# Four 64x64 tiles for the feature products, retrieval's sums two batches behind, and a Newton root on GpSimd

## Chip, cores and metric

One core of a Trainium2 chip. The metric is the device time of one execution in microseconds (us). The kernel is written in Bass: each engine (TensorE, VectorE, ScalarE, GpSimd, SyncE) has its own program, and engines wait for each other on counting semaphores.

## What is computed

The reference, cut. `x` is 16 batches of 64 channels by 128 steps by 64 variables; tokenizing makes 16 x 512 tokens of 64 features.

```python
h = tokens(x) @ W.T                        # patches of 16, stride 8, rfft, 64 features
xn = layernorm(h)
keys, queries, values = xn @ Wk, xn @ Wq, xn @ Wv
alr = sigmoid(xn @ Wlr + blr) * 0.1
lmm(Ws, bs, x): for i in 0, 1: x = x + silu(x @ Ws[i] + bs[i])
gWs, gbs = grad(sum(mean((lmm(Ws, bs, keys) - values) ** 2) * alr))
nWs, nbs = adamw_step(Ws, gWs), adamw_step(bs, gbs)   # p * (1 - LR WD) - LR g / (|g| + eps)
h = h + lmm(nWs, nbs, queries)
n2 = layernorm(h)
z = relu(n2 @ Wi.T + bi)
for l in 0, 1: z = relu(z @ Ws_l.T + routed expert + biases + z)
out = h + z @ Wo.T + bo
```

All products are to hold f32 precision.

## The kernel before

The work is a line of stages, each over the 16 batches of 1024 tokens' worth of columns (a batch is a [128, 512] tile: two halves of 64 features by 512 tokens).

**Tokenize** (L365 on TensorE, L634, L838, L1136): 12 f32 products per batch with the folded weights (L376 to L380, L405), the sum `h_new`, a turn into rows (L388), the norm on VectorE and ScalarE (L847 to L868), a turn back (L395). ScalarE copies the turned bank into `x_hi` (L646) and VectorE subtracts it from the bank into `x_lo` (L873): two parts in the reduced-precision type fp32r whose sum is the value.

**Learn** (`learn`, L423, L681, L905, L1154), in a round i: TensorE makes z (`z_w`, the product Wk W0), K and, a batch behind, V. `product` (L344) does each in three fp32r passes of 128x128 block-diagonal weights over 512 columns. ScalarE makes silu(z) and the derivative (L688 to L693), VectorE adds (L914, `y1k`), TensorE makes the second layer (L455), ScalarE its tanh and silu (L704 to L710), GpSimd and VectorE the error (L1161, L918 to L924). TensorE turns y1k, dz0 and dz1 into rows (L442, L449, L477), which ScalarE and VectorE copy (L715, L698, L937), and sums the weight gradients over them (L464, L466: pairs in the upper and lower 64 partitions of one bank). L481 takes the error back through the second layer. Batches i, i - 1 and i - 2 are in work at once. In each engine's program the order of these instructions is fixed; L698 (`dz0_rows`, batch i - 2) stands fourth on ScalarE, behind L688, L691 and L693 of batch i, and L464 behind L455 on TensorE and waits for L698 (`dz0_in_rows`).

**Update** (L494 to L506, L951 to L979): the gradients are turned and multiplied with Wk, VectorE makes the step in a chain of small instructions (L958 to L968), and TensorE multiplies the new W0 with Wq; VectorE splits that into `r_w`.

**Retrieve** (L509 to L553, L724 to L770, L981 to L1047, L1174 to L1198): for batch i TensorE makes z (`r_w`) and q (`q_w`) in three passes each, ScalarE silu (L728), VectorE the middle sum y1 (L987), TensorE the second layer (L523), ScalarE silu (L734), GpSimd adds h (L1178), VectorE sums both (L994). On VectorE the order is `middle(i)`, `retrieved(i - 1)`, then a part of the second norm of finished pairs of batches: sums, centring, sum of squares, scaling. The root of the first pair is ScalarE's (L751), whose table is another than silu's. TensorE turns pairs back (L531) and turns the normed rows (L543). From batch 11 on, GpSimd also adds the shared and the routed expert's weights (L1183).

**Experts** (L579, L772, L1049, L1205): four groups per batch with their own weights; input product in fp32r by 64-row halves (L592), two layers (L558), output (L574), residual, store.

## Time and profile before

| | us |
|---|---|
| median of 3 runs | 432.19 (431.99 to 437.67) |
| the profiled execution | 432.02 |
| its span, first to last instruction | 430.1 |
| busy: TensorE, VectorE, ScalarE, GpSimd | 397.1, 280.2, 241.3, 172.9 |

Stages start at about 9 (tokenize), 137 (learn), 253 (update), 259 (retrieve) and 309 us (experts). A busy TensorE is not TensorE at its peak: records of matmuls overlap, since each lasts from its first column to the landing of its last. An f32 matmul is two passes (two records), an fp32r one and a turn one.

### The profile page before, as it was taken

How to read it: one execution, taken by the hardware profiler on the slowest of the kernel's cores; microseconds unless marked ns; L12 is line 12 of the kernel's file. 1: busy time of each engine (PE TensorE's matmuls, PEld its weight loads, DVE VectorE, ACT ScalarE, POOL GpSimd, SP SyncE). 2: the span in 40 equal slices, each digit the busy share in tenths (PEclk: the TensorE clock that was granted, in tenths of full speed). 3: DMA queues.
4: the chain of work that ended last, by engine and by line, in shares of the span. 5: the costliest groups of instructions: out<-in, count | busy, mean ns of one | idle time of the engine just before them, and what ended most of it. 6: DMA issues, size and time to landing. Idle time of an engine off the chain costs nothing.

```text
span 430.1 us, 7294 instructions
## 1 busy us (share of the span) xinstructions
PE 397.1 (92%) x2221; PEld 266.3 (62%) x2221; DVE 280.2 (65%) x440; ACT 241.3 (56%) x436; POOL 172.9 (40%) x240
## 2 busy tenths in 40 slices
PE   5999999999998699999999868996878999999995
PEld 4455555555554467677677645654557878787785
DVE  1256565665666598888888945666787877877332
ACT  2154343443444878778788504684676565656541
POOL 1412212113112243543543602443797568666640
PEclk9999999999999699999999999998999999999997
DMA  8976767767730000000000000320000010110101
GB/s 337 401 302 246 267 269 276 273 241 286 277 110 0 0 2 2 1 0 0 0 0 0 2 0 0 105 82 24 2 1 26 24 52 24 50 50 27 49 37 62
DMA packets 7513, 42.02 MB, mean 98 GB/s; under 512 B 834, under 2 KB 834, under 8 KB 3010
## 3 DMA queue, kind: packets, MB, share of 16 engines
q1 hardware_dynamic: 7490, 41.74, 25.5%
q8 instruction: 11, 0.18, 0.2%
q14 instruction: 12, 0.10, 0.1%
HBM read 37.54 MB, written 4.19 MB: 97 GB/s over the span
## 4 chain that ended last, share of the span: by engine, by line
PE 77%; issue 7%; DVE 6%; POOL 5%; ACT 2%; DMA 1%; POOLq 1%; ACTq 0%; DVEq 0%
PE bank L405 13%; PE bank L558 13%; PE bank L376 10%; PE bank L574 7%; POOL arena L1178 4%; PE bank L455 3%; PE bank L481 3%; PE bank L592 3%; PE bank L378 3%; PE bank L464 2%; PE bank L347 2%; PE bank L349 2%; PE bank L348 2%; PE bank L477 2%; PE bank L388 2%
## 5 line engine op out<-in xcount | busy, mean ns | idle before, releaser
L1183 POOL TENSOR_TENSOR arena<-hT,W 128x129 f32<-128x129 f32 x128 | 59.5, 496 | 31.1 <-DVE arena L1092 26.3
L558 PE MATMUL bank<-arena 128*128 128x256 f32 x256 | 59.8, 386 | 3.9 <-DVE arena L1057 1.6
L405 PE MATMUL bank<-arena,patch_w 128*128 128x512 f32 x128 | 57.6, 592 | 0.0
L558 PEld LDWEIGHTS bank<-arena 128*128 128x128 f32 x256 | 45.0, 189 | 13.5 <-ACT arena L796 5.0
L1140 POOL COPY hT<-arena 128x512 f32 (+1 forms) x16 | 9.8, 611 | 96.3 <-DVE arena L881 96.3
L376 PE MATMUL bank<-arena,patch_w 128*128 128x512 f32 x96 | 47.5, 603 | 0.8 <-DVE patch_end L834 0.8
L1161 POOL TENSOR_TENSOR arena<-arena 128x512 f32<-128x512 f32 x16 | 20.7, 1291 | 59.8 <-ACT arena L710 59.8
L643 ACT ACTIVATE arena<-arena 128x512 f32<-128x512 f32 x16 | 10.1, 629 | 57.9 <-DVE arena L852 57.9
L796 ACT ACTIVATE arena<-bank,arena 128x256 f32<-128x256 f32 x64 | 26.5, 471 | 27.7 <-PE bank L558 27.7
L405 PEld LDWEIGHTS bank<-arena,patch_w 128*128 128x128 f32 x128 | 23.1, 190 | 23.4 <-issue 23.4
L1178 POOL TENSOR_TENSOR arena<-hT,arena 128x512 f32<-128x512 f32 x16 | 20.7, 1294 | 40.3 <-ACT arena L734 40.3
L574 PEld LDWEIGHTS bank<-W,arena 128*128 128x128 f32 x256 | 30.7, 197 | 4.7 <-issue 3.2
L574 PE MATMUL bank<-W,arena 128*128 128x64 f32 x256 | 32.1, 281 | 1.3 <-issue 1.3
L847 DVE TENSOR_REDUCE stats<-bank 128x8 f32<-128x512 f32 x16 | 11.1, 691 | 28.8 <-PE bank L388 28.8
L1092 DVE TENSOR_SCALAR arena<-bank,arena 128x256 f32<-128x256 f32 x32 | 14.0, 479 | 22.0 <-PE bank L558 21.5
L376 PEld LDWEIGHTS bank<-arena,patch_w 128*128 128x128 f32 x96 | 16.9, 191 | 15.4 <-issue 14.3
L1169 POOL TENSOR_TENSOR arena<-rows,alr 128x520 f32 (+1 forms) x16 | 24.1, 1510 | 0.0
L464 PEld LDWEIGHTS bank<-arena 128*64 128x64 f32 x256 | 16.1, 137 | 12.8 <-issue 12.8
L994 DVE TENSOR_TENSOR arena<-arena 128x512 f32<-128x512 f32 x16 | 12.1, 757 | 15.5 <-POOL arena L1178 15.5
L455 PE MATMUL bank<-arena,W 128*128 128x512 f32 x32 | 17.5, 629 | 3.8 <-DVE arena L914 3.8
L464 PE MATMUL bank<-arena 128*64 128x65 f32 x256 | 18.1, 223 | 1.6 <-ACT arena L698 1.6
L523 PE MATMUL bank<-arena,n_bd 128*128 128x512 f32 x32 | 17.7, 637 | 1.7 <-DVE arena L987 1.5
(178 smaller groups left out, 925.1 us busy)
## 6 DMA issues: line engine op xcount, KB each, us to landing
arena<-x SPq DMA_DIRECT2D x32, 1024.0 KB, 4.8
out<-arena SPq DMA_DIRECT2D x16, 256.0 KB, 2.0
hT<-experts SPq DMA_DIRECT2D x2, 1096.5 KB, 5.2
W<-pack SPq DMA_DIRECT2D x1, 1123.0 KB, 10.0
hT<-tokw SPq DMA_DIRECT2D x1, 580.0 KB, 3.7
route_sb<-route SPq DMA_DIRECT2D x1, 0.2 KB
```

Of the source, the lines that this page charges most:

```text
L376: last = mm(P_ODD[k][:, :], lhs, xm[:, 1, :, t], start=(t == 0), stop=(t == HALF - 2))
L405: last = mm(P_EVEN[:, :], patch_w[:, t, 1:3].rearrange("p a b -> p (a b)"), xm[:, 0, :, t], start=(t == 0), stop=(t == HALF - 1))
L455: mm(A_Z1[:, :], w["w1_bd"], y1k[:, k], start=True, stop=True).then_inc(z1_done, 1)
L464: mm(A_G[0:64, 0:XW], dz0_rows[:, k, t], x_rows[:, k, t], start=first, stop=final, skip_group_check=True)
L523: mm(R_Z1[:, :], n1_bd[:, :], y1[:, i % 2], start=True, stop=True).then_inc(rz1_done, 1)
L558: last = mm(E_H[out_at + g // 2][:, (g % 2) * GC:(g % 2 + 1) * GC], wuse[:, l, n % 2 * GROUPS + g, 0:HID], hid[:, g * GC:(g + 1) * GC], st ...
L574: last = mm(E_O[par][:, m * D:(m + 1) * D], hidF[:, p % 2, NJ * par + m], w["wot"], start=True, stop=True)
L796: f(hid1[:, g * GC:(g + 1) * GC], E_H[second + g // 2][:, (g % 2) * GC:(g % 2 + 1) * GC], ACT.Relu, bias=wuse[:, 0, par * GROUPS + g, HID: ...
L1161: tt(dd[:, k], y1k[:, k], s1[:, k], ALU.add).then_inc(ss_done, 1)
L1169: tt(x_rows[:, other], rows[:, bass.ds((i - 1) * 2 * TILES, 2 * TILES), :], rate, ALU.mult).then_inc(x_scaled, 1)
L1178: tt(hs[:, i % 2], cols(hT, i), p1[:, i % 2], ALU.add).then_inc(hs_done, 1)
L1183: last = tt(wuse[:, l, n % 2 * GROUPS + g], wr[:, l, bass.ds(e, 1)].rearrange("p o n -> p (o n)"), w[("ws0", "ws1")[l]], ALU.add)
```

## The change

- z, K, V and q are made by `part_product`: f32 weights [128, 64] (the matrix twice, one above the other) in place of block-diagonal parts; a call does one half h of the contraction rows, two matmuls with 64 columns of weights over 256 elements each, into half h of the bank's columns. Halves of different products alternate, and the second half of a product waits for the first. `x_hi` and `x_lo` become `xT`; ScalarE's copy is all that makes it. The normed rows are stored in another order, so that a turned batch comes out in the old layout.
- The loop over learn's rounds on TensorE is written out.
- In the update, the absolute value is taken straight from the bank, W0's kept part is multiplied with Wq ahead of time and the step is added on top, and `r_w` is one copy. TensorE multiplies the identity with itself into a bank that nobody reads, 4, 1 and 6 times.
- Retrieval's sums go to `retrieved(i - 2)`, y1 has three buffers. The parts of the second norm move by some batches; the first pair's root is a Newton iteration on GpSimd, spread over batches 7 to 9. GpSimd takes one group's weights of both layers per batch instead of two of one layer.
- Entering the experts, the last second layer stands ahead of the input product, and `sum_pair(2)` is there.

```diff
-            def product(out, weight, i, stop=True):
-                mm(out, weight[1], cols(x_hi, i), start=True, stop=False)
-                mm(out, weight[0], cols(x_lo, i), start=False, stop=False)
-                return mm(out, weight[0], cols(x_hi, i), start=False, stop=stop)
+            def part_product(out, weight, i, h, done):
+                part = slice(D * h, D * h + D)
+                for r in range(2):
+                    last = mm(out[D * r:D * r + D, h * COLS // 2:(h + 1) * COLS // 2], weight[part],
+                              xT[part, bass.ds(i * COLS + r * (COLS // 2), COLS // 2)], start=True, stop=True,
+                              skip_group_check=True)
+                last.then_inc(done, 1)
...
             def learn(i, k):
                 other = 1 - k
                 if real(i):
                     pe.wait_ge(stored, i + 1)
                     if since(i, 1):
                         pe.wait_ge(e0_done, i)
-                    product(A_Z0[:, :], pair_of(z_w), i).then_inc(z0_done, 1)
+                    part_product(A_Z0, z_w, i, 0, z0_half)
+                if real(i - 1):
+                    if since(i, 2):
+                        pe.wait_ge(dd_done, i - 1)
+                    part_product(A_V, w["wv_dd"], i - 1, 1, v_half)
+                if real(i):
                     if since(i, 1):
                         pe.wait_ge(y1k_done, i)
-                    product(A_K[:, :], pair_of(k_w), i).then_inc(k_done, 1)
+                    part_product(A_K, w["wk_dd"], i, 0, k_half)
+                    pe.wait_ge(z0_half, i + 1)
+                    part_product(A_Z0, z_w, i, 1, z0_done)
                 if real(i - 1):
-                    if since(i, 2):
-                        pe.wait_ge(dd_done, i - 1)
-                    product(A_V[:, :], pair_of(v_w), i - 1).then_inc(v_done, 1)
+                    pe.wait_ge(v_half, i)
+                    part_product(A_V, w["wv_dd"], i - 1, 0, v_done)
+                if real(i):
+                    pe.wait_ge(k_half, i + 1)
+                    part_product(A_K, w["wk_dd"], i, 1, k_done)
+                if real(i - 1):
                     pe.wait_ge(y1k_done, i)
...
-            steps(pe, 2, 2, learn, done=2)
+            for i in range(2, B + 2):
+                learn(i, i % 2)
...
+            part_product(R_Q[0], wq, 0, 0, rq_half)
+            part_product(R_Q[1], wq, 1, 1, rq_half)
+            pe.wait_ge(rq_half, 2)
+            part_product(R_Q[0], wq, 0, 1, rq_done)
+            part_product(R_Q[1], wq, 1, 0, rq_done)
+            pe.wait_ge(y1k_in_rows, B)
+            spare_passes(4)
+            pe.wait_ge(learn_dve, 7)
+            mm(A_K[:, 0:D], w["wqt_dd"][0:64], adam[0:64, 0, 0:D], start=False, stop=True).then_inc(learn_pe, 1)
+            spare_passes(1)
+            pe.wait_ge(learn_dve, 9)
...
+            spare_passes(6)
...
             def first_layer(i):
...
+                pe.wait_ge(p0_done, i - 1)
+                part_product(z_bank, r_w, i, 0, rz0_half)
+                pe.wait_ge(y1_done, i - 1)
+                part_product(q_bank, wq, i, 1, rq_half)
+                pe.wait_ge(rz0_half, i + 1)
+                part_product(z_bank, r_w, i, 1, rz0_done)
+                pe.wait_ge(rq_half, i + 1)
+                part_product(q_bank, wq, i, 0, rq_done)
...
                 if real(i - 2):
                     act.wait_ge(back_turned, i - 1)
-                    f(cols(x_hi, i - 2), P_X[:, :], ACT.Copy).then_inc(hi_stored, 1)
+                    f(cols(xT, i - 2), P_X[:, :], ACT.Copy).then_inc(stored, 1)
...
-                if i == 9:
-                    root_pair(0)
-                if i in (7, 12):
-                    square_pair(i // 12)
...
+                if i in (6, 13):
+                    square_pair(i // 13)
...
-                    dve.wait_ge(hi_stored, i - 1)
-                    tt(cols(x_lo, i - 2), P_X[:, :], cols(x_hi, i - 2), ALU.subtract).then_inc(stored, 1)
...
-            nc.vector.tensor_copy(adam[:, 0], g).then_inc(learn_dve, 1)
-            dve.wait_ge(learn_dve, 3)
-            stt(adam[:, 1], adam[:, 0], -1.0, adam[:, 0], ALU.mult, ALU.max).then_inc(learn_dve, 1)
+            ts(adam[:, 1].bitcast(I32), g.bitcast(I32), 0x7FFFFFFF, None, ALU.bitwise_and).then_inc(learn_dve, 1)
...
                 middle(i)
-                if i >= 1:
-                    retrieved(i - 1)
-                if i == 5:
-                    dve.wait_ge(normed, B)
-                if i in (5, 7, 13):
-                    sum_pair((5, 7, 13).index(i))
-                if i in (6, 11):
-                    centre_pair(i // 11)
-                if i in (8, 15):
-                    sum_squares(i // 15)
-                if i == 10:
+                if i >= 2:
+                    retrieved(i - 2)
+                if i in (5, 9):
+                    sum_pair(i // 9)
+                if i == 11:
                     scale_pair(0)
-                if i in (12, 14):
-                    turned_low(0, (i - 12) // 2)
+                if i in (6, 12):
+                    centre_pair(i // 12)
+                if i in (7, 14):
+                    sum_squares(i // 14)
+                if i in (13, 15):
+                    turned_low(0, i // 15)
...
+            def root_step(n, done):
+                pool.wait_ge(newton_step, 4 * n + 3)
+                tt(t, rate, rate, ALU.mult).then_inc(newton_step, 1)
+                pool.wait_ge(newton_step, 4 * n + 4)
+                tt(t, t, half, ALU.mult).then_inc(newton_step, 1)
+                pool.wait_ge(newton_step, 4 * n + 5)
+                ts(t, t, 1.5, None, ALU.add).then_inc(newton_step, 1)
+                pool.wait_ge(newton_step, 4 * n + 6)
+                tt(rate, rate, t, ALU.mult).then_inc(done, 1)
...
                 retrieved(i)
+                if i == 7:
+                    root_guess()
+                if 7 <= i <= 9:
+                    root_step(i - 7, newton_step if i < 9 else rate2_done)
```

## Rows read from the trace of the kernel before

**Rows 1.** Busy time by stretch; PE TensorE, PEld its weight loads; counts in brackets, then clock.
```profile
22.00:130.00 108.00, 108.00 (x355) 55.90 (x354) 64.39 (x109) 46.74 (x84) 22.73 (x28) 1.00 0.67 252
...
160.00:240.00 80.00, 80.00 (x703) 57.97 (x701) 68.04 (x101) 64.41 (x100) 35.42 (x26) 1.00 0.00 0
...
285.00:300.00 15.00, 11.20 (x46) 7.32 (x45) 8.19 (x11) 8.61 (x13) 4.50 (x4) 0.89 0.23 75
...
330.00:410.00 80.00, 79.81 (x489) 63.98 (x488) 55.88 (x82) 48.22 (x104) 52.63 (x99) 1.00 0.11 40
```
**Rows 2.** The chain that ended last, first and last of 13 pieces: start, length, what.
```profile
159.10 0.86 PE bank L481 x2
...
235.89 0.86 PE bank L481 x2
```
**Rows 3.** Timeline of TensorE in learning: start, length, line, tiles, count.
```profile
189.32 0.27 PE L464 MATMUL bank<-arena 128*64 128x65 f32 x1
189.32 0.27 PE L466 MATMUL bank<-arena 128*64 128x65 f32 x1
189.42 0.22 PE L464 MATMUL bank<-arena 128*64 128x65 f32 x1
...
190.40 0.66 PE L477 MATMUL bank<-W,arena 128*128 128x128 f32 x4
190.89 1.02 PE L481 MATMUL bank<-arena,W 128*128 128x512 f32 x2
...
192.22 0.40 PE L349 MATMUL bank<-x_hi,z_w 128*128 x1
...
194.73 1.02 PE L455 MATMUL bank<-arena,W 128*128 128x512 f32 x2
195.75 0.24 PE L464 MATMUL bank<-arena 128*64 128x65 f32 x1
```
**Rows 4.** Timeline of ScalarE in the same stretch; in brackets the idle time before and who ended it.
```profile
192.78 0.69 ACT L688 ACTIVATE arena<-bank,W 128x512 f32<-128x512 f32 x1 [0.85 <-PE bank L349]
...
195.01 0.60 ACT L698 ACTIVATE arena<-bank 128x512 f32<-128x512 f32 x1
```
**Rows 5.** Timeline of GpSimd in retrieval: the first, the twelfth and the last of 16 sums.
```profile
263.62 1.30 POOL L1178 TENSOR_TENSOR arena<-hT,arena 128x512 f32<-128x512 f32 x1 [16.54 <-ACT arena L734]
...
299.33 1.31 POOL L1178 TENSOR_TENSOR arena<-hT,arena 128x512 f32<-128x512 f32 x1 [6.45 <-ACT arena L734]
...
311.70 1.27 POOL L1178 TENSOR_TENSOR arena<-hT,arena 128x512 f32<-128x512 f32 x1
```
**Rows 6.** Timeline of retrieval, a pair turned back on TensorE.
```profile
275.13 1.04 PE L531 MATMUL bank<-W,arena 128*128 128x128 f32 x8
```
**Rows 7.** Timeline of retrieval, all engines, 285 to 295 us.
```profile
285.23 1.28 ACT L751 ACT_TABLE_LOAD   x1
...
291.69 2.28 DVE L1025 TENSOR_TENSOR arena<-arena,stats 128x1024 f32<-128x1024 f32 x1
...
294.02 0.66 PE L543 MATMUL bank<-W,arena 128*128 128x128 f32 x4 [3.23 <-DVE arena L1025]
```
**Rows 8.** Timeline of TensorE, the experts' input product by halves of 64 rows.
```profile
309.20 0.40 PE L592 MATMUL bank<-x_lo,wi_w 64*128 64x512 f32 x2
```
**Rows 9.** Timeline of VectorE between tokenizing and learning.
```profile
141.81 0.68 DVE L873 TENSOR_TENSOR x_lo<-bank,x_hi 128x512 fp32r<-128x512 f32 x1
```
**Rows 10.** Timeline of VectorE in the update.
```profile
254.98 0.29 DVE L958 COPY adam<-bank 128x130 f32<-128x130 f32 x1 [0.75 <-PE bank L500]
...
258.56 0.47 DVE L977 TENSOR_TENSOR r_w<-bank,r_w 64x64 fp32r<-64x64 f32 x2
```
**Rows 11.** Timeline of GpSimd at the start, a small instruction.
```profile
12.26 0.19 POOL L1118 TENSOR_SCALAR half_b<-W 128x2 f32<-128x2 f32 x1 [10.38 <-DMA W<-pack]
```
**Rows 12.** Timeline at the entry to the experts, VectorE and TensorE.
```profile
311.31 1.21 DVE L1016 TENSOR_REDUCE stats<-arena 128x16 f32<-128x1024 f32 x1
...
313.32 3.69 PE L558 MATMUL bank<-arena 128*128 128x256 f32 x16 [1.55 <-DVE arena L1057]
```

More of the change, by code:

```diff
@@ L181, in tower @@
         at[0] = 0
-        p0, p1, hs, y1 = (scratch(2, COLS) for _ in range(4))
+        p0, p1, hs = (scratch(2, COLS) for _ in range(3))
         h2 = scratch(2, NJ, 2 * V)
+        at[0] = 27 * COLS
+        y1 = scratch(3, COLS)
         at[0] = 0
@@ L416, in _ @@
             pe.wait_ge(added, B)
-            pe.wait_ge(setup_pool, 1)
-            pe.wait_ge(split_done, 1)
-            def pair_of(a):
-                return [a[:, part] for part in range(2)]
             def learn(i, k):
@@ L673, in _ @@
             act.wait_ge(setup_pe, 1)
-            act.wait_ge(setup_pool, 1)
-            for h in range(2):
-                part = slice(64 * h, 64 * h + 64)
-                last = f(z_w[part, 0, 64 * h:64 * h + 64], P_W[part, 0:64], ACT.Copy)
-            last.then_inc(setup_act, 1)
+            f(z_w[:, :], P_W[:, 0:64], ACT.Copy).then_inc(setup_act, 1)
             steps(act, 1, 2, tokenize, done=1)
@@ L895, in _ @@
             ts(route_ix[:], route_f[:, 1], -1.0, float(EXPERTS), ALU.mult, ALU.add).then_inc(route_step, 1)
-            dve.wait_ge(setup_act, 1)
-            for h in range(2):
-                part, at_h = slice(64 * h, 64 * h + 64), slice(64 * h, 64 * h + 64)
-                last = tt(z_w[part, 1, at_h], P_W[part, 0:64], z_w[part, 0, at_h], ALU.subtract)
-            last.then_inc(split_done, 1)
             steps(dve, 1, 2, tokenize, done=1)
```

164 lines of the change are left out of this document (92 added, 72 removed).

## Prediction

> **What bounds the kernel now.** I read the busy time by stage first [rows 1]: tokenizing (22 to 130 us), learning (160 to 240 us) and the experts (330 to 410 us) have TensorE busy in all or nearly all of the time, retrieval between them has not. Two of these are touched by the change only where they begin: tokenizing loses a VectorE subtraction per batch there, but VectorE is busy for 64.39 of 108 us, so nothing is gained.
>
> Learning repeats exactly: the chain has thirteen pieces of L481, the first at 159.10, the last at 235.89 [rows 2], so a round is 76.79 / 12 = 6.40 us. Full TensorE does not say that TensorE's work alone sets it. In the timeline [rows 3] L455 starts at 194.73, its two passes of 0.43 end at 195.59, and L464 starts at 195.75. ScalarE [rows 4] starts the silu of z (L688) at 192.78 and its fourth instruction, L698, at 195.01; it ends at 195.61, and L464 reads its result. So two limits stand within 0.1 us of each other: TensorE's queue, and a loop: z product, four ScalarE instructions, weight gradient L464, turn L477, back product L481, z product of the next batch. The loop's legs: L688 to L464 is 195.75 - 192.78 = 2.97; L464 to L477 is 190.40 - 189.32 = 1.08; L477 to L481 0.49; L481's passes 0.86, so the z product starts at 191.75. It ends at 192.22 + 0.40 = 192.62, 0.87 later: three passes of about 0.23 and a tail of 0.17 before the result counts. ScalarE starts 0.16 after that [rows 4]. Sum: 2.97 + 1.08 + 0.49 + 0.86 + 0.87 + 0.16 = 6.43, the round within 0.03.
>
> Retrieval is different: GpSimd's sums L1178, one per batch, run from 263.62 to 311.70 [rows 5], 15 intervals in 48.1 us, with one idle time of 6.45 us. A batch costs TensorE 6 x 0.233 = 1.40 for two products and 0.86 for the second layer, 2.26; a pair turned back adds 8 passes, 1.04 - 0.16 = 0.88 [rows 6], six times in these batches, and two turns 0.44 each: 15 x 2.26 + 5.3 + 0.9 = 40.1. So 8.0 us of the 48.1 are stalls. Their source: a table load of 1.28 us on ScalarE for the root, and a second one like it behind, to get silu back; then the scaling L1025, 2.28 us, and TensorE waiting 3.23 us at the turn L543 for it [rows 7]. In 285 to 300 us the granted clock is 0.89 on average [rows 1]: a part ran at 1.2 GHz.
>
> **The products as tiles.** The three passes per product go; four matmuls over 64 rows, 64 columns of weights and 256 elements come, of two passes each as every f32 matmul here, so 0.43 per matmul. No row shows a 64x64 tile. From below, all matmuls side by side: 0.43 for two rows of tiles. From above, one after another: 4 x 0.43 = 1.71 per product against 0.70. The nearest rows speak for side by side: L464 and L466, neighbours in columns, both start at 189.32, and the second L464 follows only at 189.42, behind the first L466 [rows 3]; L592's two row halves start together and take 0.40, as one does [rows 8]. I take side by side, by columns and rows.
>
> But the second half of a product waits on a semaphore for the first (`z0_half`). From the end of L481: the change of tile shape 0.15 (L455's end to L464 is 0.16), first half 0.43, tail 0.17, the semaphore about 0.1 (ScalarE's release of L464 costs 0.14, TensorE's of L688 0.16 [rows 3, 4]; from below nothing), second half 0.43, tail 0.17: 1.45 to the end of z, where it was 0.87. While it waits, V's and K's halves run behind it, so TensorE's own work falls from 2.09 to about 1.7 a round; this gains nothing, since the loop is what is late. L455 now waits for VectorE, and L464 for L698. A round: 6.40 + (1.45 - 0.87) = 6.98; since TensorE's queue and the loop shared the old round to within 0.1, I take 0.50, 6.90. Rounds 3 to 15 are thirteen: **+6.5 us**. Ends: +0.1 a round if the change of shape and the semaphore are free (+1.3), +1.4 a round if nothing runs side by side (+18).
>
> A rule of the Trainium skill speaks against my reading. TensorE: Matmul & The Clock Gate, Part 3, says that matmuls start and end strictly in program order. These rows disagree with it at one place: L466's first pass starts ahead of L464's second [rows 3]. What it would give is a rival below.
>
> The loop of learning on TensorE is written out instead of looped, and its waits are constants: the round has no gap of its queue on the path, so I cost it at 0 (bounds -0.1 to +0.1 a round).
>
> **Tokenize to learn.** The new layout of the normed rows makes strided reads and writes on three engines. Bounds: as now, or twice; it is hidden by TensorE's full time [rows 1]. In the last batches the subtraction L873 (0.68) [rows 9] no longer stands before the next sum on VectorE, which mostly waits there for others: **-0.2**; ends 0 and -1.4, two such.
>
> **The update.** VectorE loses the copy L958 (0.29), a step of the parameters from the path (as long, with a semaphore each), and three of four instructions for the first weights (L977 and its like, two in 0.47): about 1.4 [rows 10]. Against it: the first z ends 0.6 later for its two halves, and the 4 spare products of the identity (8 passes of 0.11, as in L531, 0.88) end about 0.3 after the product behind them could start. The sum is **-0.5**; ends -1.4 and +0.6. The 6 products behind (1.3) are hidden by the silu (0.69 [rows 4]) and the middle sum as long behind it; uncovered they would cost 1.3.
>
> **Retrieval.** Per batch: 0.15 for the tiles' shape, two halves of 0.43 with about 0.27 between them, 0.20 back to full shape, 0.86: 2.34, in place of 2.26. Here z and q fill each other's rows, so TensorE stays the limit: 15 x 2.34 + 5.3 + 0.9 = 41.3. The sums two batches behind take VectorE's wait for GpSimd out of the way of the next middle sum; three buffers allow it. Newton's 15 small GpSimd instructions replace the first root and both table loads. No row shows one: between 0.19 (128x2) [rows 11] and 1.30 (128x512) [rows 5]; 16 columns stand next to the former, with a semaphore 0.25 each. Seven in one batch are 1.75, beside GpSimd's 1.30; the pace is some 2.8, and two batches of lead cover the 0.25 over. New waits: the squares moved to batch 6, where ScalarE waits for VectorE's centring in the same batch; behind it queues the silu of batch 7, and VectorE and TensorE wait for that: about 1.2 late, of which 0.5 shows. The scaling, up to 2.28, stays on VectorE, in batch 11: 0.5. So 42.3 against 48.1: **-5.8**; ends -8 and, if a stall like the present one comes back, -1.
>
> **Entry to the experts.** VectorE's sum of squares L1016 (1.21) stood before the instruction that TensorE waits 1.55 for [rows 12]; it comes a batch sooner. The sum of pair 2 that comes in (1.2) falls where VectorE waits for TensorE. **-1.0**; ends -1.5 and +1.
>
> The sum: -0.2 + 6.5 - 0.5 - 5.8 - 1.0 = -1.0. The profiled execution took 432.0 (span 430.1 and 1.9 around it), 0.2 below the median of 432.19. So **431.0 us**: two large terms that cancel.
>
> **Rivals.**
> A, learning does not get longer. For it: the two limits stand so close that a cheaper semaphore shows at once; against it: two halves with a tail each cannot end sooner than 1.2. With +1.3 for learning: 425.8; with the retrieval's low end 423.6. Takes 425.
> B, the passes start in program order. Then a tile's second pass holds everything behind it, and each matmul takes a place of 0.213 in the queue: z, eighth in it, ends 8 x 0.213 + 0.21 + 0.15 + 0.17 = 2.24 after L481, 1.37 over the present 0.87, +17 over thirteen rounds; retrieval's eight matmuls take 1.92 + 0.35 + 0.86 = 3.13 a batch, 0.8 over mine, +12. So 431 + 10.5 + 12 = 453. It decides as soon as a half takes over 0.6. This is the page's rule quoted above.
> C, retrieval's stall moves to the squares, the scaling or Newton's chain, whose results are wanted in order by ScalarE and VectorE. For it: ScalarE's new wait in batch 6; against it: three batches between root and scaling. It gives back 5: 436.
>
> **How the numbers follow.** Forecast 0.50, A 0.26, B 0.09, C 0.15. The forecast's own range is 426 to 435. Reaching into A and C, and leaving out B, the range is 420 to 441. Two per cent, about what a measurement of this kernel can tell from no change, is 8.6 us: faster than 423.4 is the lower part of A and the forecast with more from retrieval and the entry, 0.22; slower than 440.8 is B and a part of C, 0.13; the rest 0.65.
>
> **What would show it.** The round of L481 at 6.9 us (A: 6.5; B: 7.7), with L464 waiting for L698 in each; a product's halves apart by some 0.27 us; no table load between the first sums of retrieval and its last, L1178 to its last in 42 us, no idle of 6 us on GpSimd. I am wrong on the largest term if the round stays at 6.4, and on retrieval if a TensorE wait of 3 us at the turn remains.

## The result and the profile after

The changed kernel takes 439.75 us, the median of 10 runs (436.30 to 441.28); the kernel before took 433.24 on the same chips (431.47 to 437.82). The ratio is 1.013, with a 95% interval of 1.009 to 1.018: some 6 us slower, inside the two per cent that pass for no change, but beyond the measurement's own uncertainty. The forecast was 431.0, its own range 426 to 435 (420 to 441 with two of the rivals). A ratio, here and below, leaves out runs that were over 1.5 per cent slower than the fastest of their kernel.

The profiled execution took 438.6 us with a span of 436.7. Its page, busy time and granted clock (a column is 10.9 us):

```profile
PE 405.2 (93%) x2645; PEld 250.0 (57%) x2645; DVE 271.7 (62%) x418; ACT 235.6 (54%) x432; POOL 175.8 (40%) x247
...
PEclk9999999999997799999999976999998999999998
```

VectorE lost 8.5 us of work and ScalarE 5.7 against before; 6.9 of VectorE's lie in 22 to 130 us, where TensorE is busy all the time. What the reader is to see is the 7 and the 6 in the clock line, columns 24 and 25, from 251 to 273 us: that is the update, and the kernel before had 1.00 there.

The surest comparison of two traces of a staged kernel is by milestones that both have. I take, from the timelines: the first and the last start of learning's back product (L481 before, L499 after: 15 rounds), the first and the sixteenth start of retrieval's second layer (L523, L565), and the end of the last instruction of an engine. The stretches between them, for the two kernels and all runs told of below:

| kernel | learning | update | retrieval | rest | profiled execution |
|---|---|---|---|---|---|
| before | 95.66 | 13.54 | 48.05 | 117.73 | 432.0 |
| after | 100.32 | 18.49 | 43.91 | 119.15 | 438.6 |
| e1_no_spare | 100.34 | 15.26 | 45.41 | 119.15 | 437.4 |
| e2_moves | 100.33 | 19.23 | 43.34 | 116.83 | 438.6 |
| e3_retrieval | 95.67 | 13.54 | 43.88 | 119.05 | 429.3 |
| e4_half_z | 103.43 | 13.04 | 43.98 | 119.06 | 436.6 |
| e5_spare_rounds | 100.32 | 13.04 | 45.44 | 120.40 | 435.8 |
| e6_k_first | 100.32 | 18.50 | 43.91 | 120.67 | 442.7 |
| e7_half_z_swap | 102.29 | 13.03 | 43.98 | 120.52 | 436.9 |
| e8_retr_moves | 95.66 | 13.54 | 41.32 | 117.82 | 427.8 |
| e9_half_z_late_scale | 96.71 | 13.03 | 43.98 | 119.15 | 430.0 |
| e10_mended | 100.39 | 13.04 | 42.55 | 116.88 | 430.0 |
| e11_mended_unrolled | 98.26 | 13.03 | 42.55 | 117.58 | 430.4 |
| e12_retr_moves_only | 95.76 | 13.55 | 43.93 | 116.59 | 426.7 |

After minus before: learning +4.7, update +5.0, retrieval -4.1, the rest +1.4; with -0.3 ahead of learning that is the 6.6 us between the two traces.

That -0.3 says nothing of the change. The first back product starts at 152.05 to 154.78 us in the 14 traces, and in each of them the clock falls between tokenizing and learning, in the kernel before too (the 6 in column 14 of its page):

```profile
PEclk9999999999999699999999999998999999999997
```

Over 130 to 155 us the granted clock is 0.80 to 0.86 in all 14, some 7 to 10 us at 1.2 GHz. No run filled that stretch.

**Learning.** The timeline of after, all engines, two rounds:

```profile
199.34 1.02 PE L499 MATMUL bank<-arena,W 128*128 128x512 f32 x2
...
200.30 0.43 PE L359 MATMUL bank<-xT,z_w 64*64 64x256 f32 x2
...
200.31 0.43 PE L359 MATMUL bank<-xT,W 64*64 64x256 f32 x2
...
200.56 0.38 PE L359 MATMUL bank<-xT,z_w 64*64 64x256 f32 x2
...
201.01 0.43 PE L359 MATMUL bank<-xT,z_w 64*64 64x256 f32 x2
...
201.71 0.69 ACT L728 ACTIVATE arena<-bank,W 128x512 f32<-128x512 f32 x1 [1.34 <-PE bank L359]
...
202.49 0.69 DVE L947 TENSOR_TENSOR arena<-bank,arena 128x512 f32<-128x512 f32 x1 [0.56 <-ACT arena L728]
...
203.33 1.10 PE L473 MATMUL bank<-arena,W 128*128 128x512 f32 x2 [0.20 <-DVE arena L947]
...
205.94 1.02 PE L499 MATMUL bank<-arena,W 128*128 128x512 f32 x2
...
208.44 0.69 ACT L728 ACTIVATE arena<-bank,W 128x512 f32<-128x512 f32 x1 [1.47 <-PE bank L359]
...
209.42 0.69 DVE L947 TENSOR_TENSOR arena<-bank,arena 128x512 f32<-128x512 f32 x1 [0.90 <-PE bank L460]
...
210.25 1.10 PE L473 MATMUL bank<-arena,W 128*128 128x512 f32 x2 [0.54 <-DVE arena L947]
```

z's first half starts at 200.30 and V's, on the other rows, at 200.31: the tiles do run side by side, by rows and by columns. The second passes of z's tiles follow at 200.56, behind the first passes of V's. The second half of z starts 0.71 us after the first. ScalarE begins silu(z) 2.37 us after the start of L499 in this round and 2.50 in the next; before [rows 3, 4] it was 192.78 - 190.89 = 1.89, and 199.08 - 197.33 = 1.75 in the round behind it. From there the path goes over VectorE's y1k (L947) to the second layer L473, on which TensorE waits. Rounds alternate, 6.59 and 6.92 us, against 6.40 before.

**The update.** Windows of after, TensorE only (stretch, length, busy time and count, then the granted clock), and the timeline behind them:

```profile
254.00:256.00 2.00, 0.66 (x4) 1.00 0.00 0
256.00:258.00 2.00, 1.50 (x32) 0.69 0.03 8
258.00:262.00 4.00, 4.00 (x25) 0.50 0.00 0
262.00:270.00 8.00, 7.77 (x44) 0.50 0.00 0
```

```profile
262.59 0.29 DVE L998 SCALAR_TENSOR_TENSOR adam<-bank,adam 128x130 f32<-128x130 f32 x1
263.20 2.07 PE L514 MATMUL bank<-W 128*128 128x128 f32 x8
265.20 0.69 PE L536 MATMUL bank<-adam,W 64*128 64x64 f32 x2
...
268.85 2.34 PE L514 MATMUL bank<-W 128*128 128x128 f32 x12
...
271.02 0.59 PE L565 MATMUL bank<-arena,n_bd 128*128 128x512 f32 x1
```

The clock falls to the lower level, 1.2 GHz, at about 256.7 us, behind the last rounds of learning, in which TensorE has little to do, and comes back at about 270.4. In between eight spare passes (L514) take 2.07 us and twelve 2.34, where e5, below, has 1.16 and 1.61 at a clock of 1.00. These products of the identity (two passes each), written to fill waits, then are the path: the step is there at 262.88, but L536 stands behind four spare products until 265.20, and the first second layer, L565, behind six until 271.02.

**Retrieval and the entry.** The timeline of after around retrieval's largest stall, and at the entry to the experts:

```profile
285.90 2.29 DVE L1039 SCALAR_TENSOR_TENSOR arena<-stats,rows 128x1024 f32<-128x1024 f32 x1
...
288.22 1.06 ACT L787 ACTIVATE arena<-arena 128x1024 f32<-128x1024 f32 x1 [1.55 <-DVE arena L1039]
...
290.51 1.26 POOL L1205 TENSOR_TENSOR arena<-hT,arena 128x512 f32<-128x512 f32 x1 [3.40 <-ACT arena L776]
290.69 0.70 PE L565 MATMUL bank<-arena,n_bd 128*128 128x512 f32 x1 [1.07 <-DVE arena L1016]
...
321.69 1.21 DVE L1032 TENSOR_REDUCE stats<-rows 128x16 f32<-128x1024 f32 x1
322.82 0.86 DVE L1127 TENSOR_SCALAR arena<-bank,arena 128x256 f32<-128x256 f32 x2
323.21 1.99 POOL L1252 TENSOR_TENSOR rows<-rows,W 128x1024 f32<-128x1024 f32 x1
323.61 2.68 DVE L1039 SCALAR_TENSOR_TENSOR arena<-stats,rows 128x1024 f32<-128x1024 f32 x1
...
327.16 1.32 PE L600 MATMUL bank<-arena 128*128 128x256 f32 x5 [3.45 <-issue]
```

No table load is left in retrieval, the 6.45 us of GpSimd [rows 5] are 3.40, TensorE's 3.23 us at the turn [rows 7] are 1.07 at L565. What is left is the squares L787 waiting 1.55 us for the centring L1039, with two silus behind. At the entry the sum L1032 stands in front of L1127 and of another L1039, which runs beside GpSimd's L1252 and takes 2.68 us; TensorE's next batch waits 3.45 us. Behind that wait the clock falls once more, to 0.57 in 328 to 332 us.

### The profile page after: what moved, and what is told of

It is laid out like the page before. It is cut to its first block, busy times and chain, and to the rows that moved or that the text cites. A ratio compares the mean times of both kernels' runs of the same rounds, so it can differ in the third digit from the quotient of the medians.

```text
span 436.7 us, 8029 instructions
## 1 busy us (share of the span) xinstructions
PE 405.2 (93%) x2645; PEld 250.0 (57%) x2645; DVE 271.7 (62%) x418; ACT 235.6 (54%) x432; POOL 175.8 (40%) x247
## 4 chain that ended last, share of the span: by engine, by line
PE 83%; DVE 7%; ACT 5%; issue 4%; DMA 1%; DVEq 0%; ACTq 0%
PE bank L419 13%; PE bank L600 12%; PE bank L389 10%; PE bank L359 9%; PE bank L616 7%; PE bank L473 4%; PE bank L499 3%; PE bank L636 3%; PE bank L482 3%; PE bank L565 3%; PE bank L391 3%; DVE arena L947 2%; PE bank L495 2%; PE bank L585 2%; PE bank L401 2%
## 5 line engine op out<-in xcount | busy, mean ns | idle before, releaser
L1210 POOL TENSOR_TENSOR arena<-hT,W 128x129 f32<-128x129 f32 x128 | 60.9, 508 | 32.7 <-DVE arena L1127 32.1
L600 PE MATMUL bank<-arena 128*128 128x256 f32 x256 | 61.5, 394 | 3.6 <-issue 3.5
L600 PEld LDWEIGHTS bank<-arena 128*128 128x128 f32 x256 | 46.2, 194 | 13.7 <-ACT arena L837 4.0
L359 PE MATMUL bank<-xT,W 64*64 64x256 f32 x384 | 51.5, 411 | 0.2
L616 PEld LDWEIGHTS bank<-W,arena 128*128 128x128 f32 x256 | 29.7, 192 | 4.7 <-issue 3.2
L616 PE MATMUL bank<-W,arena 128*128 128x64 f32 x256 | 31.1, 275 | 1.3 <-issue 1.3
L1127 DVE TENSOR_SCALAR arena<-bank,arena 128x256 f32<-128x256 f32 x32 | 14.0, 478 | 21.1 <-PE bank L600 20.6
L473 PE MATMUL bank<-arena,W 128*128 128x512 f32 x32 | 18.5, 662 | 8.2 <-DVE arena L947 8.2
L359 PEld LDWEIGHTS bank<-xT,W 64*64 64x64 f32 x384 | 21.8, 138 | 7.2 <-PE bank L359 2.0
L359 PE MATMUL bank<-xT,z_w 64*64 64x256 f32 x128 | 22.4, 430 | 0.0
```

The costliest lines, as they stand in the source:

```text
L359: last = mm(out[D * r:D * r + D, h * COLS // 2:(h + 1) * COLS // 2], weight[part], xT[part, bass.ds(i * COLS + r * (COLS // 2), COLS // 2) ...
L473: mm(A_Z1[:, :], w["w1_bd"], y1k[:, k], start=True, stop=True).then_inc(z1_done, 1)
L600: last = mm(E_H[out_at + g // 2][:, (g % 2) * GC:(g % 2 + 1) * GC], wuse[:, l, n % 2 * GROUPS + g, 0:HID], hid[:, g * GC:(g + 1) * GC], st ...
L616: last = mm(E_O[par][:, m * D:(m + 1) * D], hidF[:, p % 2, NJ * par + m], w["wot"], start=True, stop=True)
L1210: last = tt(wuse[:, l, n % 2 * GROUPS + g], wr[:, l, bass.ds(e, 1)].rearrange("p o n -> p (o n)"), w[("ws0", "ws1")[l]], ALU.add)
```

## The experiments

Four questions stood: does retrieval gain by itself, why did the clock fall, what are the two placements worth, and what sets a round of learning. Ratios are to the kernel before on the same chip, with 95% intervals.

**e3: retrieval alone.** The kernel before, with three passes per product and its own update, and only retrieval's part of the change:

```diff
-                if i >= 1:
-                    retrieved(i - 1)
+                if i >= 2:
+                    retrieved(i - 2)
...
-                if i == 9:
-                    root_pair(0)
...
+                if 7 <= i <= 9:
+                    root_step(i - 7, newton_step if i < 9 else rate2_done)
```

> The kernel before with the retrieval's part of the change alone (sums two batches behind with three buffers, the root spread over batches); products in three passes with one operand each and the update as before. Theory: retrieval is what gains: from first to last second layer 42 to 44 us instead of 48.05; the learning rounds stay at 6.40 us, the granted clock in the update stays at 1.00, the entry to the experts is some 2 us longer; the time is 428 to 431, against 433 of the kernel before. Rival one: the retrieval's gain needs the four tiles (its batch is bound by TensorE's passes), then it stays above 46 us and the time is that of before within 1 us. Rival two: the fall of the clock in the update comes from no part of the products; then it is seen here too, and the first second layer is 2 us or more later than before.

427.95 us, ratio 0.990 (0.987 to 0.994). Retrieval falls to 43.88, as far as in the full change: the gain is the order of the sums and the root, not the tiles. Learning is 95.67, so the 4.7 us there come with the products and TensorE's written-out loop, both of which e3 leaves out; no run has one without the other. The rest is 1.3 longer than before, as in the full change. And the clock: it is 1.00 in the update, but falls right behind it, at the start of retrieval, with TensorE's work up to there that of the kernel before. So the tiles are not needed for a fall, and the second rival is half right.

**e1: no spare passes.**

```diff
-            spare_passes(4)
...
-            spare_passes(1)
...
-            spare_passes(6)
```

> The changed kernel without its three groups of spare TensorE passes (4, 1 and 6 of them) in the update; all else as changed. Theory: in the update the clock falls to 1.2 GHz although the spare passes run, and at that level they stand in the path themselves (2.07 us before y1's first piece is ready, 2.34 us before the second layer); without them the first second layer of the retrieval starts 2 to 3 us sooner against the start of the learning rounds, and the time falls by 2 to 3 us, to about 437. Rival: the spare passes are what brings the clock back at the retrieval's start; without them the granted clock stays at 0.50 into the first batches of the retrieval, which then take over 3 us each instead of 2.41, and the time rises by 2 to 4 us, to about 442.

440.13 us, ratio 1.017 (1.013 to 1.021). The update is 3.2 us shorter (15.26), as the theory has it, and the time does not fall: 1.5 us are lost again in retrieval, whose first batch takes 3.80 us at the low clock, as the rival has it for that one batch, and the mean granted clock of the runs was no better (0.961 to 0.968, after 0.966 in all but one). The granted clock in 258 to 262 us is 0.50 again: the spare passes are not what makes it fall, nor do they hold it where they stand.

**e5: spare passes earlier.** Nine more, in the waits of learning's last two rounds:

```diff
+                if isinstance(i, int) and i == B + 1:
+                    for _ in range(5):
+                        mm(A_K[:, 0:128], w["ident"], w["ident"], start=True, stop=True)
                 if real(i - 2):
                     pe.wait_ge(dz0_done, i - 1)
...
+                if isinstance(i, int) and i >= B:
+                    for _ in range(2):
+                        mm(A_K[:, 0:128], w["ident"], w["ident"], start=True, stop=True)
                 if real(i - 2):
                     pe.wait_ge(y1k_in_rows, i - 1)
```

> The changed kernel with nine more spare TensorE passes, in the waits of learning's last two rounds (two ahead of each round's gradient passes, five ahead of the last turn of dz0), where TensorE sits idle for 0.8, 1.5 and 0.8 us; all else as changed. Theory: the clock falls in the update because TensorE drains in these rounds (busy 1.16, 1.52 and 0.66 us of 2 in three stretches right before the granted clock falls from 1.00 to 0.50); with them filled the clock stays at 1.00, the update is 13 us instead of 18.5 (13.04 where the run with half of z left out kept its clock), and the time is 433 to 435. Rival: the fall has to do with the tile products themselves or with where the execution happens to stand, not with these waits; the clock still falls, the update stays at 18 to 19 us and the time at 438 to 441.

Windows of this run, TensorE only:

```profile
254.00:256.00 2.00, 1.60 (x13) 1.00 0.00 0
256.00:258.00 2.00, 1.67 (x38) 1.00 0.03 8
258.00:262.00 4.00, 3.85 (x36) 1.00 0.00 0
```

The clock stays at 1.00 and the update is 13.04 us, 5.45 shorter than in after and 0.5 shorter than before. The median is 435.66, ratio 1.006 (1.003 to 1.010), 0.7 more than the theory's upper end: in this trace the clock falls later, to 0.67 in 288 to 292 us, behind the stall at the squares. One idle stretch filled, the next one showed. The runs agree with the trace: the mean granted clock is 0.976 to 0.984 in all ten, where after has 0.966 in all but one, and e6, on this run's chip and without the nine passes, 0.965 to 0.966 in three of four.

**e2: two instructions moved.**

```diff
-                if i in (6, 13):
+                if i in (7, 13):
                     square_pair(i // 13)
...
-                if i in (5, 9):
-                    sum_pair(i // 9)
+                if i in (5, 9, 13):
+                    sum_pair((5, 9, 13).index(i))
...
                     retrieved(B - 1)
-                    sum_pair(2)
```

> The changed kernel with two instructions put elsewhere: the third sum of a pair (sum_pair(2)) back in the retrieval's batch 13 instead of the entry to the experts, and the first squares (square_pair(0)) in ScalarE's batch 7 instead of 6. Theory: the sum delays the bias addition and the last centring by 1.2 us in the entry, and the square that waits for the centring holds up a silu by 1.5 us in the retrieval; both go: the entry shrinks by 1.2 to 2.5 us, the retrieval by 1 to 1.5 us, the time by 2 to 4 us. Rival: what sets both is the centring itself, lengthened from 1.2 to 2.3 and 2.7 us beside GpSimd; the waits are then only renamed, and the time changes by less than 0.5 us.

The same place of the entry in this run's timeline:

```profile
324.31 0.88 DVE L1126 TENSOR_SCALAR arena<-bank,arena 128x256 f32<-128x256 f32 x2
325.11 1.28 DVE L1039 SCALAR_TENSOR_TENSOR arena<-stats,rows 128x1024 f32<-128x1024 f32 x1
326.62 1.99 POOL L1251 TENSOR_TENSOR rows<-rows,W 128x1024 f32<-128x1024 f32 x1
327.25 1.10 PE L600 MATMUL bank<-arena 128*128 128x256 f32 x4 [1.13 <-POOL arena L1209]
```

A sum of 1.21 us less in front, and the centring starts before GpSimd's long addition instead of behind its start: 1.28 us, not 2.68. The rest is 2.3 us shorter, as forecast, in a trace in which the clock also stays at 1.00 in 328 to 332 us; retrieval only 0.6 in this trace, where the low clock reaches into it. The median is 432.26, ratio 0.998 (0.992 to 1.004), more than the theory wanted: of its four runs two took 429.8 us at a mean granted clock of 0.989, and two 434.7 and 438.6 at 0.968 to 0.970. Up to the end of the update this program is the changed kernel's own, so by the mean clock the fall there comes in some executions and not in others; the one trace shows a run that had it.

**e10: the mended change**, both moves and the nine passes together, nothing left out.

> The changed kernel, with nothing left out, with the third sum of a pair in batch 13, the first squares in batch 7, and the nine spare passes in learning's last two rounds. Theory: the parts stand apart and add up: learning 100.3 us as changed, update 13.0 at a clock of 1.00, retrieval 41 to 43.5, the rest 117 to 118; the time is 430 to 432, that of the kernel before within 1 us. Rival: the clock falls somewhere else in its place (as at 288 to 292 us in the run with the spare passes alone) and gives the gain back: 434 to 436.

430.29 us in ten runs (429.65 to 432.04), ratio 0.996 (0.993 to 0.998); mean granted clock 0.988 or 0.989 in every one. The parts add up: learning +4.7, update -0.5, retrieval -5.5, the rest -0.9. That the median is so near the forecast of 431.0 is in part chance: learning costs 1.8 us less than forecast, and two instructions stand elsewhere.

**e4: half of z left out.**

```diff
-                    part_product(A_Z0, z_w, i, 0, z0_half)
+                    part_product(A_Z0, z_w, i, 0, z0_done)
...
-                    pe.wait_ge(z0_half, i + 1)
-                    part_product(A_Z0, z_w, i, 1, z0_done)
```

> The changed kernel with the second half of learning's z product left out, with the wait ahead of it (half of z's columns is not computed, so what is learned differs; the first half signals the end of z). Theory: a learning round is a loop of latencies, z to ScalarE to TensorE's second layer and turns and back to z, and the second half with its wait is 0.5 to 0.6 us of it; a round falls from 6.74 to 6.1 to 6.3 us, the 13 rounds by 5.5 to 8 us, the time to about 433. Rival: a round is as long as TensorE's work; the half that is left out is 0.43 us of streaming at most and was hidden beside waits, so a round falls by 0 to 0.15 us and the time by under 2 us.

Ratio 1.010 (1.007 to 1.013), from two of the four runs (436.6 and 436.8; the others took 446.2 and 446.3 at a mean clock of 0.955). Theory and rival are both wrong. The round rises, to 6.95 us. The timeline shows by whom:

```profile
195.38 1.06 POOL L1194 TENSOR_TENSOR arena<-rows,alr 128x520 f32 x1
195.50 1.49 DVE L975 SCALAR_TENSOR_TENSOR arena<-arena 128x512 f32<-128x512 f32 x1
...
197.02 0.69 ACT L729 ACTIVATE arena<-bank,half_b 128x512 f32<-128x512 f32 x1 [0.83 <-DVE arena L975]
```

The silu does start 0.6 sooner, but VectorE's dz0 (L975) starts 0.12 us after GpSimd's scaling of the rows (L1194) and takes 1.49 us instead of the 0.80 of after. y1k stands behind dz0 on VectorE, ScalarE's tanh waits for dz0, and a second loop, through dz0, is now the longer one.

**e7: the scaling ahead of the sum** on GpSimd, half of z left out as in e4.

```diff
-                if real(i):
-                    pool.wait_ge(y1k_done, i + 1)
...
-                    tt(dd[:, k], y1k[:, k], s1[:, k], ALU.add).then_inc(ss_done, 1)
...
                     tt(x_rows[:, other], rows[:, bass.ds((i - 1) * 2 * TILES, 2 * TILES), :], rate, ALU.mult
                        ).then_inc(x_scaled, 1)
+                if real(i):
+                    pool.wait_ge(y1k_done, i + 1)
...
+                    tt(dd[:, k], y1k[:, k], s1[:, k], ALU.add).then_inc(ss_done, 1)
```

> The changed kernel with half of learning's z product left out, as in the earlier run (half of z's columns is not computed), and GpSimd's scaling of the rows put ahead of its sum y1k + s1 instead of behind it. Theory: without half of z a round is 6.95 us because VectorE's dz0 step starts 0.12 us after GpSimd's scaling and takes 1.49 us beside it instead of 0.8; y1k stands behind it on VectorE and ScalarE's tanh waits for it. With the scaling in GpSimd's idle time (4.7 us ahead of the sum) dz0 takes 0.7 to 0.8 us, and a round falls to 6.1 to 6.4 us; the 13 rounds are 7 to 10 us shorter than in that run. Rival: the round is bound elsewhere (gradient passes behind ScalarE's copy of dz0's rows): it stays at 6.8 us or more.

Ratio 1.010 (1.006 to 1.015), a round of 6.86: this edit missed its aim. The scaling's wait is long fulfilled when its turn comes, so it starts right behind the sum whichever stands first in the code, 0.21 us ahead of dz0, which takes 1.40 us.

**e9: the scaling made to wait for dz0**, half of z left out.

```diff
                 if real(i - 1):
+                    pool.wait_ge(dz0_done, i)
                     if since(i, 3):
                         pool.wait_ge(gw_done, i - 2)
```

> The changed kernel with half of learning's z product left out, as in the two earlier runs (half of z's columns is not computed), and GpSimd's scaling of the rows made to wait for VectorE's dz0 of the same round; the scaling stood right behind GpSimd's sum in both earlier runs, whichever came first in the code, and beside dz0. Theory: with dz0 alone at 0.7 to 0.8 us instead of 1.4 to 1.5, y1k and ScalarE's tanh start that much sooner and z's half is then what is saved: a round falls from 6.95 to 6.2 to 6.4 us, below the 6.59 of the shorter rounds of the changed kernel. Rival: something else on TensorE bounds the round: it stays at 6.6 us or more.

```profile
193.37 0.69 DVE L975 SCALAR_TENSOR_TENSOR arena<-arena 128x512 f32<-128x512 f32 x1
...
194.34 1.06 POOL L1195 TENSOR_TENSOR arena<-rows,alr 128x520 f32 x1 [1.13 <-DVE arena L975]
...
201.42 1.22 DVE L949 SCALAR_TENSOR_TENSOR arena<-arena 128x512 f32<-128x512 f32 x1
```

dz0 takes 0.69 to 0.80 us, and the round falls to 6.43 and 6.57, learning from 103.4 to 96.7. Half of z left out and the scaling's wait together are worth 0.25 us a round against after; no run has the wait alone. That is less than the theory's 0.35 or more. In every second round the scaling now meets L949, 1.22 us instead of 0.68; that this is what is missing is not shown. 432.7 us, ratio 1.001 (0.997 to 1.005).

**e6: K's second half ahead of V's.**

```diff
+                if real(i):
+                    pe.wait_ge(k_half, i + 1)
+                    part_product(A_K, w["wk_dd"], i, 1, k_done)
                 if real(i - 1):
                     pe.wait_ge(v_half, i)
                     part_product(A_V, w["wv_dd"], i - 1, 0, v_done)
-                if real(i):
-                    pe.wait_ge(k_half, i + 1)
-                    part_product(A_K, w["wk_dd"], i, 1, k_done)
```

> The changed kernel with learning's second half of the K product ahead of V's last half, instead of behind it; nothing left out. Theory: in every second round (6.92 us, against 6.59) y1k waits for K's second half, 0.28 us beyond the silu; with K first all rounds are 6.5 to 6.6 us, the learning rounds are 1.5 to 2.5 us shorter in sum and the time falls by as much. Rival: the round is set by the loop through dz0, GpSimd and ScalarE, as in the run with half of z left out (6.95 us), and K is only late beside it: rounds stay at 6.7 to 6.95 us and the time does not fall.

The rounds are the same to 0.01 us, 6.59 and 6.92. Its four runs go from 433.55 to 442.69 us, so the rounds decide, not the time. The two halves use different rows, as z's and V's do above, and their order in the queue changes nothing; what y1k waits for in the longer rounds is not K.

**e11: learning's rounds written out** on ScalarE, VectorE and GpSimd, on top of e10.

```diff
-            steps(act, 2, 2, learn, done=1)
+            for i in range(1, B + 2):
+                learn(i, i % 2)
...
-            steps(dve, 1, 2, learn, done=1)
+            for i in range(1, B + 1):
+                learn(i, i % 2)
...
-            steps(pool, 1, 2, learn)
+            for i in range(B + 1):
+                learn(i, i % 2)
```

> The same as the run before it, and learning's rounds written out on ScalarE, VectorE and GpSimd instead of a loop of two rounds (TensorE's are written out already). Theory: the longer rounds, 6.92 us against 6.59, are those in which ScalarE and VectorE turn their loop (the silu starts 2.50 us after the back product instead of 2.36, y1k 0.29 us after the silu instead of 0.09); written out, all rounds are 6.59 to 6.6 us, learning takes 98.2 to 98.5 us instead of 100.3, and the time falls by 2 us against the run before it. Rival: the alternation comes from the two buffers (even and odd rounds), not from the loop: 6.92 and 6.59 stay.

Two rounds of this run (L505 is the back product, L734 the silu, L954 y1k):

```profile
194.02 1.02 PE L505 MATMUL bank<-arena,W 128*128 128x512 f32 x2
...
196.39 0.69 ACT L734 ACTIVATE arena<-bank,W 128x512 f32<-128x512 f32 x1 [1.34 <-PE bank L359]
...
197.17 0.69 DVE L954 TENSOR_TENSOR arena<-bank,arena 128x512 f32<-128x512 f32 x1 [0.29 <-ACT arena L734]
...
200.61 1.02 PE L505 MATMUL bank<-arena,W 128*128 128x512 f32 x2
...
202.98 0.69 ACT L734 ACTIVATE arena<-bank,W 128x512 f32<-128x512 f32 x1 [1.34 <-PE bank L359]
...
203.76 0.69 DVE L954 TENSOR_TENSOR arena<-bank,arena 128x512 f32<-128x512 f32 x1 [0.65 <-ACT arena L734]
```

All rounds are 6.59: the silu 2.37 us after the back product and y1k 0.09 after the silu, in each. The turn of a loop cost 0.13 on ScalarE and 0.20 on VectorE in every second round, since both engines' first instruction of the loop's body is on the path. Learning is 2.1 us shorter, the time 428.52, ratio 0.990 (0.985 to 0.995).

**e12 and e8: the better version.** e12 is e3 with the two moves; e8 has sixteen spare passes besides: nine in learning's last two rounds, three and two in the update, two ahead of the first second layer.

```diff
+            pe.wait_ge(y1k_in_rows, B)
+            spare_passes(3)
             pe.wait_ge(learn_dve, 8)
             mm(A_K[:, 0:D], w["wqt_dd"][0:64], params[0:64, 0:D], start=True, stop=True).then_inc(learn_pe, 1)
+            spare_passes(2)
```

> The kernel before with the retrieval's part alone, the third sum in batch 13 and the first squares in batch 7, without the spare passes of the run that had 424.5 us. Theory: placement alone gives learning 95.7, update 13.5, retrieval 41 to 43, the rest 117 to 118, and what the spare passes add is a clock that holds: without them the granted clock falls in some executions, and the time is 425 to 428. Rival: the spare passes do nothing, and the time is 424 to 425 here too.

> The kernel before with the retrieval's part alone, with the third sum of a pair in the retrieval's batch 13 and the first squares in ScalarE's batch 7, and with spare passes in the waits of the last two learning rounds (nine), of the update (five) and ahead of the first second layer (two); products in three passes. Theory: learning 95.7 us, update 13.5 us at a clock of 1.00, retrieval 43 to 44 us, the rest 110 us; the time is 424 to 426, some 1.5 per cent below the kernel before. Rival: the clock falls in the update or at the retrieval's start all the same (as in the run of the retrieval's part alone, 0.62 and 0.50 there), and the time is 427 to 429.

Windows at the end of the update and the start of retrieval, e12 first, then e8, then the kernel before:

```profile
256.00:260.00 4.00, 1.89 (x9) 1.00 0.00 0
260.00:268.00 8.00, 7.24 (x17) 0.57 0.00 0
```

```profile
256.00:260.00 4.00, 3.59 (x23) 1.00 0.00 0
260.00:268.00 8.00, 7.04 (x30) 1.00 0.01 2
```

```profile
256.00:260.00 4.00, 1.88 (x9) 1.00 0.00 0
260.00:264.00 4.00, 3.03 (x12) 1.00 0.00 0
```

e12 takes 427.89, ratio 0.989 (0.983 to 0.996); e8 424.50 (423.07 to 427.83), ratio 0.980 (0.975 to 0.985): the lowest ratio here, clear of the kernel before. Against e12 the two intervals overlap a little and the chips differ; the mean clock is 0.991 in four of e8's six runs and 0.979 to 0.981 in all of e12's. e8's trace is of its slowest run. The theory's 110 us for the rest was wrong (117.82), so its time came out partly by chance. Where e12's clock falls to 0.57, e8's stays, and retrieval is 41.32 us instead of 43.93. With the tiles, at the same clock and with the same moves, it is 42.55 (e10): they cost retrieval 1.2 us. The kernel before had e12's idle times and in its profile no fall behind them.

## Why the prediction was wrong

The four large terms, as predicted and as measured (the fifth, -0.2 ahead of learning, is less than that stretch varies between traces):

| | predicted | after | at a clock of 1.00 |
|---|---|---|---|
| learning | +6.5 | +4.7 | +4.7 (e10) |
| update | -0.5 | +5.0 | -0.5 (e10) |
| retrieval | -5.8 | -4.1 | -5.5 (e10, with the two moves) |
| entry and what follows | -1.0 | +1.4 | -0.9 (e10, with the two moves) |

**The update is the step that failed.** "The sum is -0.5" was right for the instructions: e5, e10 and e11 measure 13.03 to 13.04 against 13.54. What failed is what the step took for granted, that they run at the clock that the trace of before showed there, and with it "the 6 products behind (1.3) are hidden". The price of the fall is 18.49 - 13.04 = 5.45 us, most of the 7.6 us between the forecast and the profiled execution, and 3.2 of it are the spare passes, which at half the clock do not fit into the waits for which they were counted (without them, in e1, 1.5 of the 3.2 go to retrieval instead). Rows 1 had the warning: 0.89 in 285 to 300 us, a fall behind an idle stretch, and the clock line of before had another, ahead of learning. I read the first as a cost of that stall and did not ask behind which other idle stretches the clock could fall.

**Learning: the delay was right, its size and the way it closes the loop were not.** The silu was expected 0.86 + 1.45 + 0.16 = 2.47 us after the start of the back product; it comes at 2.37 and 2.50. The step that was off is "I take 0.50": the round grew by 0.35. The old round had more slack at this place than the 0.1 us I gave it. Timeline of before, two rows:

```profile
199.86 0.69 DVE L914 TENSOR_TENSOR arena<-bank,arena 128x512 f32<-128x512 f32 x1
...
201.16 0.59 PE L455 MATMUL bank<-arena,W 128*128 128x512 f32 x1
```

y1k ended at 200.55 and L455 came 0.61 later, when TensorE's queue let it. z being 0.6 later used up most of this first (L473 of after starts 0.15 behind y1k, so 0.46 was free), and in every second round the turn of the loop, which had been hidden in it, was added. I had followed the loop over L698 alone; the branch over y1k is the one that TensorE waits on now, so the sign "with L464 waiting for L698 in each" failed too. e4 shows that a third, over dz0 and GpSimd, is near enough to be the longest, 6.95 us, when two engines meet.

**Retrieval: as predicted in kind, 1.7 short in size.** The first batches take 2.31, 2.41 and 2.42 us (L565 at 271.02, 273.33, 275.74, 278.16), where 2.34 was worked out. Of ScalarE's wait at the squares I wrote "about 1.2 late, of which 0.5 shows"; it is 1.55, and 1.07 shows on TensorE, because the centring took 2.29 us beside GpSimd's sum. With the squares a batch later, e10 has 42.55, and 42.3 was the forecast, which had 0.5 for the squares in it. That the gain does not need the tiles is shown by e3, and that they cost 1.2 us here by e8 and e10.

**Entry: the sign was wrong.** "The sum of pair 2 that comes in (1.2) falls where VectorE waits for TensorE" failed: it stands in front of two instructions that TensorE's next batch needs (L1127 and, behind the centring, L1091, which ends at 326.95), and pushes the centring into GpSimd's addition. e2 takes it out and gets 2.3 us back, the fall of the clock behind the wait among them.

**The rivals.** A (learning does not get longer) is out: 6.59 and 6.92 against 6.40. B is out: the first passes of two tiles start at 200.30 and 200.31, and the two column tiles of a half (x2) take the 0.43 us of one pass. The Trainium skill, TensorE: Matmul & The Clock Gate, Part 3, has matmuls start and end strictly in program order; here the second passes of z's tiles (200.56) start behind the first passes of V's (200.31), where B had a tile's second pass hold up all that stands behind it. C had the right place, the squares, and gave it 5 us; it is 1.4. None of them was what made the kernel slower.

What stays open is why the clock falls in one execution and not in another with the same waits. e4, e7 and e9 have the idle last rounds of after and kept 1.00 through the update, while two of e4's four runs had a mean of 0.955; two of four runs of e2 had the mean clock of a run without that fall; the kernel before had runs from 431.0 us at a mean of 0.988 to 435.6 at 0.966. Shown is only the one direction: where the waits of learning's last rounds and of the update were filled (e5, e8, e10, e11), the clock was 1.00 from learning's first back product up to the start of retrieval in every profile. Of the ten other profiles four fell in the update (after, e1, e2, e6) and two right behind it (e3, e12); the mean clocks of e5's and e10's ten runs are the stronger evidence.

The Trainium skill, TensorE: Matmul & The Clock Gate, Part 1, says that the window in which the chip watches TensorE runs free and does not begin anew with a kernel. That could make two executions of one program differ as e2's did; no run here varied that alone.

## What to carry to other kernels

Price a stage at the clock that it may lose, not only at the one that its trace shows: where the trace has one fall behind an idle stretch of TensorE, put the stage behind every other idle stretch at half speed into the range. Spare passes belong into the idle time ahead of the stage that they are to protect; in the middle of it they lengthen the path when the clock is already down. And when two limits of a round stand close together, follow every branch between two engines to its own slack before adding a delay: 0.6 us of delay cost 0.35 here, and 0.6 us taken away cost 0.2 more, since another pair of engines met.

## What was not expected of the hardware

- The fall to 1.2 GHz is not tied to one program: the same instructions up to the same place ran at 0.50 in one execution and, by the mean clock of the run, at 1.00 in another (e2: 429.8 and 438.6 us). A fall in the update costs 5.45 us, one at the start of retrieval 2.6 (e12 against e8).
- VectorE beside GpSimd is a matter of who starts first. In these rows the one that starts second takes its own time plus what is left of the other's, less some 0.14 us. dz0, 0.69 us alone, took 1.49 with 0.94 of GpSimd's scaling left (e4), 1.40 with 0.85 left (e7), and 0.80 with 0.25 left of GpSimd's sum (after). The scaling, 1.06 alone, took 1.51 with 0.59 of dz0 left (after). The centring took 1.28 when it started ahead of a small GpSimd addition (e2), and 2.29 and 2.68 when it started 0.11 and 0.40 us behind a long one (after). The Trainium skill, SBUF — State Buffer, Terms, has a pair of ports for which the two engines arbitrate, held for the full instruction, while the loser is blocked; these rows agree.
- The turn of a loop of two rounds delayed the first instruction behind it by 0.13 us on ScalarE and 0.20 on VectorE (e11 against e10).
